# Quarters of linear products before or behind the transposed items in TensorE's attention slots

**Profiler page.** One profiled execution on the slowest core, in us unless ns is written; L12 is line 12 of the kernel. 1 busy time (PEld: TensorE's weight loads), 2 busy tenths in 40 slices (PEclk: granted clock), 3 DMA queues, 4 the chain that ended last, 5 costly groups with the idle time before them and its releaser, 6 DMA issues.

```text
span 2109.9 us, 44132 instructions
## 1 busy us (share of the span) xinstructions
PE 2072.1 (98%) x17026; PEld 1600.3 (76%) x17026; DVE 1305.3 (62%) x2530; ACT 1497.6 (71%) x3373; POOL 545.0 (26%) x547
## 2 busy tenths in 40 slices
PE   7999999999999999999999999999999999999999
PEld 5677777777777777777888887777777777888887
DVE  6888888898888888973332335555656663323312
ACT  5988888998898889984342445898989995333422
POOL 4202020031313232306234143121303203351420
PEclk9999999999999999999999999999999999999999
DMA  5000102121211112114223224100102023222231
GB/s 176 11 2 16 47 11 81 37 71 46 66 51 57 46 52 66 60 47 136 88 62 110 79 84 155 43 21 22 63 22 73 17 86 111 67 89 100 61 100 40
DMA packets 73655, 135.56 MB, mean 64 GB/s; under 512 B 8188, under 2 KB 8808, under 8 KB 73448
## 3 DMA queue, kind: packets, MB, share of 16 engines
q1 hardware_dynamic: 73408, 132.72, 19.3%
q10 hardware_dynamic: 40, 0.01, 0.0%
HBM read 111.73 MB, written 20.97 MB: 63 GB/s over the span
## 4 chain that ended last, share of the span: by engine, by line
PE 96%; ACT 2%; DVE 1%; issue 1%; POOL 0%; DMA 0%; ACTq 0%; DVEq 0%
PE psum L768 19%; PE psum L769 19%; PE psum L770 19%; PE psum L883 17%; PE psum L934 9%; PE psum L919 6%; PE psum L912 3%; PE psum L875 2%; PE psum L891 1%; ACT probs L1297 0%; POOL w_lo L645 0%; ACT pT L1291 0%; ACT xin L1254 0%; ACT probs L1332 0%; DVE encT_lo L1041 0%
## 5 line engine op out<-in xcount | busy, mean ns | idle before, releaser
L1297 ACT ACTIVATE probs<-probs,rowmin 128x512 f32<-128x512 f32 x768 | 550.3, 721 | 5.8 <-DVE rowmin L1101 4.5
L1291 ACT ACTIVATE pT<-psum 128x512 f32<-128x512 f32 x768 | 453.4, 598 | 102.7 <-PE psum L883 99.7
L883 PE MATMUL psum<-ident,probs 128*128 128x128 f32 x3072 | 470.7, 276 | 3.9 <-ACT pT L1291 3.3
L883 PEld LDWEIGHTS psum<-ident,probs 128*128 128x128 f32 x3072 | 364.3, 141 | 123.8 <-issue 41.6
L1079 DVE SCALAR_TENSOR_TENSOR probs<-psum,mask 128x2048 f32<-128x2048 f32 x128 | 293.1, 2290 | 94.1 <-PE psum L919 93.4
L1101 DVE CUSTOM_DVE_ANT_0 probs<-probs,maskadd 128x512 f32<-128x512 f32 x512 | 340.4, 706 | 3.3
L1335 ACT ACTIVATE probs<-psum,vecs 128x512 f32<-128x512 f32 x116 | 80.5, 694 | 319.7 <-PE psum L770 319.7
L1128 DVE TENSOR_TENSOR hT_lo<-probs,hT_hi 128x512 fp32r<-128x512 f32 x128 | 95.0, 754 | 247.2 <-ACT hT_hi L1347 247.2
L934 PEld LDWEIGHTS psum<-pT,v_sb 128*32 128x32 f32 x6144 | 156.0, 109 | 119.7 <-issue 76.1
L1063 DVE TENSOR_TENSOR res<-psum,res 128x512 f32<-128x512 f32 x112 | 76.7, 687 | 246.7 <-PE psum L770 246.4
L768 PE MATMUL psum<-w_hi,hT_hi 128*128 128x512 f32 x512 | 200.9, 392 | 7.0 <-POOL w_lo L645 7.0
(11 more groups left out here) (96 smaller groups left out, 3667.2 us busy)
## 6 DMA issues: line engine op xcount, KB each, us to landing
w_raw<-in_L_xattn_w SPq DMA_DIRECT2D x80, 256.0 KB, 2.9
resid<-res SPq DMA_DIRECT2D x64, 256.0 KB, 2.0
xin<-resid SPq DMA_DIRECT2D x64, 256.0 KB, 4.5
res<-resid SPq DMA_DIRECT2D x64, 256.0 KB, 3.5
w_raw<-in_L_xattn_fc_w SPq DMA_DIRECT2D x40, 256.0 KB, 4.8
w_raw<-in_L_xattn_proj_w SPq DMA_DIRECT2D x40, 256.0 KB, 2.7
xin<-in_ctx SPq DMA_DIRECT2D x32, 256.0 KB, 5.1
xin<-in_x SPq DMA_DIRECT2D x16, 256.0 KB, 4.2
```

The lines of the kernel that those rows point to most:

```text
L883: end = nc.tensor.transpose(dst[:, kt * P:(kt + 1) * P], probs[:, n % PROBS, kt * P:(kt + 1) * P], ident[:, :])
L1291: nc.scalar.activation(pT[:, n % G, :, :].rearrange("p k q -> p (k q)"), psum[:, TRANS + e % 2, :], ACT.Copy)\
L1297: nc.scalar.activation(probs[:, n % PROBS, :], probs[:, n % PROBS, :], ACT.Exp, bias=rowmin[:, c:c + 1], scale=-1.0, accum_out=rowsum[:, c ...
```

**Starting point.**

| what | value |
|---|---|
| median of 3 runs | 2111.82 us (2110.24 to 2111.95) |
| the profiled execution: its time, its span | 2111.7 us, 2109.9 us |
| PE (TensorE) busy | 2072.1 us, 98% |
| ACT (ScalarE) busy | 1497.6 us, 71% |
| DVE (VectorE) busy | 1305.3 us, 62% |
| PE's share of the chain that ended last | 96% |
| granted clock of PE | 0.998 |
| ACT exponential, 768 of them | 721 ns each |
| ACT copy of a transposed item, 768 of them | 598 ns each |
| PE transposes of items waiting for ACT copies, for ACT exponentials | 3.3 us, 0.2 us |
| busy from 100 to 400 us: PE, ACT, DVE | 300.0, 262.5, 253.9 us |

**Task.**

```python
def attention(q, k, v, mask):          # 16 heads of 32 features
    scores = jnp.einsum('bhqd,bhkd->bhqk', q, k) / jnp.sqrt(jnp.float32(HD))
    scores = scores * mask - 10000.0 * (1.0 - mask)
    probs = jax.nn.softmax(scores, axis=-1)
    return jnp.einsum('bhqk,bhkd->bhqd', probs, v)
...
q, k, v = ...                          # ln_out @ w + b, 512 x 512 weights each
ctx = merge_heads(attention(split_heads(q), split_heads(k), split_heads(v), ltor_mask))
x = hidden_states + ctx @ w_ao + b_ao
...
mlp_out = gelu(ln_out @ w1 + b1) @ w2 + b2
```

**Modification.** In each attention slot of TensorE's program, the quarter of linear products is issued ahead of the item of the same number, where it was issued behind it. The other engines' programs and the turn-over at the end of a chain stay as they are.

```diff
                 for g in range(G):
+                    linear(u, s, g)
                     if not opening:
                         item_turn(G * (quad - 1) + g)
-                    linear(u, s, g)
                 if s % TT == 0 and not opening:
                     reciprocal_turn(NG * body_of(u) + s // TT - 1)
```

**Effect.** Change in run time: +1.7%.

The changed kernel takes 2146.65 us (median of 4 runs, 2145.28 to 2148.56) against 2111.12 us (4 runs) for the kernel before: ratio 1.0167, 95% interval [1.0155, 1.0179], 35.5 us more. The profiled execution has a span of 2143.5 us against 2109.9 us, 33.6 us more, at a granted clock of 0.999.

A forecast was written before the change was run, and what follows sets the result against it. TensorE, busy for 98% of the span, was taken to bound the kernel. New neighbours (12 us) and waits on ScalarE's copy (about 5 us), added to the kernel before, gave 2128 us, range 2114 to 2142.

The forecast's parts named there:

- TensorE bounds these slots: Attention slots: TensorE, busy for 98% of the span, almost never waits, so the change's cost is a sum of start-to-start distances.
- adjacency term: New neighbours in TensorE's attention slots: +0.05 us in about 87 slots, +0.08 us in 103 ending in reciprocals or tile, 12 us.
- wait term: The next slot's values wait for ScalarE's copy of the fourth item where ScalarE lags (staged tiles, weight pieces): about 5 us.
- a gain from the first item's later start: First item gets 0.8 us more for its exponentials; gains small, TensorE's waits on probabilities and copies being under 6 us.
- route to 2104 us: If ScalarE's lag stretches slots unseen, the later first item tightens them: 2104 us; faster by over 0.2% had chance 0.09.

**Why the prediction was wrong in size.**

The direction held: slower was forecast, at 2128 us with a range up to 2142 us, and 2146.65 us were measured. The loss is twice the forecast, 35.5 us instead of 16 to 17.

**Main cause.** About 25 of the 35 us are waits of TensorE for PSUM banks that ScalarE frees late. Moving the quarters (of a job of linear products) ahead starts items 1 to 3, the transposes of a probability tile each, 0.74 us later in the slot. ScalarE's run behind item 1 (copy, exponential, copy, exponential, copy, and then the eviction of the linear product) takes 3.5 us without a gap, so the linear bank comes free that much later, while the next quarter, now right behind the values, wants it 0.41 us sooner; before, in an ordinary slot, it came free 0.75 us before it was wanted. In the second layer's attention 38 slots wait there, 13.5 us (15.4 us in all slots): in 28 of them VectorE's 0.75 us for the low part of the product still follow the eviction, in 9 the eviction alone is late. When only ScalarE's program was reordered there, with the eviction ahead of the last copy and the last exponential behind it, the kernel fell from 2146.65 to 2133.74 us. In 17 slots that end with the transposes of the reciprocals and of an input tile, the latter wait some 0.55 us for the copy of the last item, which holds one of the two transpose banks: 9.2 us; with the old order in these slots alone the kernel took 2137.50 us. (These two were measured beside a kernel before of 2113.00 us, the change beside one of 2111.12 us, so their losses are 20.7 and 24.5 us against 35.5.) The 2.3 us of waits in the first layer are read from distances alone, and no run took them away by themselves.

**Step by step.**

- That TensorE bounds these slots, which almost never wait, so that the sum is one of start-to-start distances: right for the kernel before and for the slots that still don't wait. With the change some 65 of the 190 slots wait for ScalarE or VectorE at one of these two banks, and ScalarE's share of the chain that ended last goes from 2% to 10%.
- The adjacency term, what new neighbours cost, 12 us (0.05 us for an ordinary slot, 0.08 us for one that ends with the transposes of reciprocals or an input tile): right in kind, too large. Both measured 0.04 us, between 7 and 8 us in all. From an item to such transposes and from those to the scores had been read in a slot where ScalarE held the items back, 0.49 and 0.56 us; in a running slot they are 0.44 and 0.53 us. A smaller miss goes the other way: a quarter right behind the values takes 0.80 us, where 0.78 was taken.
- The wait term, 5 us, put on the values waiting for the last item's copy: this step failed. The values stayed within 0.1 us of their 1.07 us (0.90 us in the second layer) behind the scores in all but two slots, and this step cost 2.0 us in all. The slack of one consumer of ScalarE had been followed, and not that of its other two: the linear bank, emptied behind the same copy, and the bank that the transposes of an input tile need. Both waits, 15.4 and 9.2 us, are absent from the sum, and put there they make up the loss. By luck the two terms that are in the sum were together 7 us too large (17 us against 8.2 + 2.0), which hid a part of the miss.
- That a gain from the first item's later start stays small: right; before, TensorE's waits on copies and exponentials were under 6 us. The route to 2104 us, where ScalarE's lag stretched slots unseen, did not exist: the first layer's slots ran at a steady 6.77 us, or 7.20 us with one more set of transposes at the end.

A second theory fell by experiment. It held that the last item's later copy alone delayed the eviction. With the last quarter put back behind the last item the kernel still took 2148.18 us: ScalarE's run starts at item 1, and item 1 to eviction took 3.50 us although item 3 came 0.69 us earlier. The wait behind the values takes both halves of the change. With the first quarter alone put back behind its item, items 1 to 3 still late, it was gone, and the kernel took 2125.41 us. With the first quarter alone left ahead of its item, items 1 to 3 early again, 8.2 us of it were left, and the kernel took 2128.06 us.

With ScalarE's program reordered and the old order in the 17 slots together, 2127.53 us were left, 15.2 us over the kernel before: 7.7 us in steps where the adjacency cost is nearly all, 5.5 us of waits in the attention slots, and about 2 us outside these slots, whose cause stays open.

**What to carry to other kernels.**

When work is reordered on a full engine, list every buffer that its partner hands back, not the one next in line, and compute for each the time of release and the time at which the new order asks for it. Where the partner runs without a gap, its whole queue moves with its first late input, so the release is read from that input and not from the last one. Such a wait can be taken away in the partner's order alone (here 13 of the 35 us), though every variant tried stayed over the kernel before, by 12.4 us at least.

**What was not expected of the hardware.**

What a neighbour costs shows at the level of 0.1 us. Four transposes take 0.35 us to the next quarter, 0.44 us to further transposes, and 0.53 us to scores; a quarter takes 0.78 us, but two in a row take 1.47 us and not 1.56. The weight loads show it: in the kernel after, the load of an item behind a quarter starts 0.23 us ahead of its first matmul (1447.14 and 1447.37 us), that of the reciprocals behind an item 0.10 us ahead (1440.26 and 1440.36 us). The Trainium skill, page TensorE: Matmul & The Clock Gate, section Step-by-step: what each phase is for, says that weight loads can be pulled ahead of matmuls in flight while the matmuls keep the order of the program. These rows agree: a load starts ahead under the matmul in front of it, by more behind a quarter than behind an item. So does the order: an item whose exponential had ended at 1439.59 us and whose bank had been copied out at 1441.27 us started at 1443.97 us, behind a first quarter that waited for its own bank until 1443.17 us.
